# A graph network and a mixture of experts on one core: which engine copies the turned hidden rows out of PSUM

## The diff under test

The copies of the turned rows out of PSUM (three, of 128 x 512 each) go from ACT to DVE. On ACT they stood after the casts of the EARLY chunks and ahead of the tile's GELU. On DVE they are the first thing in a step, ahead of the low parts of the EARLY chunks and of the bias and normalization of the tile. In the first shared step this is behind DVE's part in the choice of slots and the tables. Their waits and their signals are the same.

```diff
--- before.py
+++ after.py
@@ -1712,14 +1712,6 @@
                     act.wait_ge(aggr_ok, j + 1)
                     nc.scalar.activation(std[:], mv[:, 1:2], ACT.Sqrt, bias=eps[:]).then_inc(std_ok, 1)
 
-                def copy_hidden(j, again):
-                    for b in range(3):
-                        act.wait_ge(h_turned, 3 * j + b + 1)
-                        if again:
-                            act.wait_ge(w2_used, j * KD)
-                        nc.scalar.copy(hT[:, 4 * b:4 * b + 4, :].rearrange("p k s -> p (k s)"),
-                                       bank[5 + b][:]).then_inc(hT_ok, 1)
-
                 def load_out_slots(j, again):
                     if again:
                         act.wait_ge(y_out, 16 * j)
@@ -1737,19 +1729,16 @@
                         g, g_next = group_of(act, j), group_of(act, j + 1)
                         with act.If(g_next - g == 1):
                             first_parts(g_next, EARLY, j + 1)
-                        copy_hidden(j - 1, again)
                         hidden(j)
                         copy_tokens(j + 1)
                         with act.If(g_next - g == 1):
                             first_parts(g_next, LATE, j + 1)
                     elif j + 1 == SHARED:
                         first_parts(1, EARLY, j + 1)
-                        copy_hidden(j - 1, again)
                         hidden(j)
                         copy_tokens(j + 1)
                         first_parts(1, LATE, j + 1)
                     else:
-                        copy_hidden(j - 1, again)
                         hidden(j)
                         copy_tokens(j + 1)
                     load_out_slots(j - 1, again)
@@ -1778,7 +1767,6 @@
                 end = final_tile(act)
                 with act.Fori(SHARED, end + 1) as j:
                     step(j, True)
-                copy_hidden(end, True)
                 load_out_slots(end, True)
                 act.wait_ge(out_idx_in, 16 * (end + 1))
                 act.sem_inc(go_act, 1)
@@ -1836,6 +1824,14 @@
                     dve.wait_ge(spread, 4 * j + 3)
                     nc.vector.scalar_tensor_tensor(out=h[:], in0=h[:], scalar=rstd[:, 0:1], in1=all_rows[:, 2 * FF:3 * FF],
                                                    op0=ALU.mult, op1=ALU.add).then_inc(hn_ok, 1)
+
+                def copy_hidden(j, again):
+                    for b in range(3):
+                        dve.wait_ge(h_turned, 3 * j + b + 1)
+                        if again:
+                            dve.wait_ge(w2_used, j * KD)
+                        nc.vector.tensor_copy(hT[:, 4 * b:4 * b + 4, :].rearrange("p k s -> p (k s)"),
+                                              bank[5 + b][:]).then_inc(hT_ok, 1)
 
                 def output(j, again, last=False):
                     dve.wait_ge(spread, 4 * (j + 1) + (1 if last else 4))
@@ -1978,6 +1974,7 @@
                     nc.vector.tensor_copy(first_i[:, :, 0], first_f[:]).then_inc(merged, 1)
 
                 def step(j, again):
+                    copy_hidden(j - 1, again)
                     if not isinstance(j, int):
                         g, g_next = group_of(dve, j), group_of(dve, j + 1)
                         with dve.If(g_next - g == 1):
@@ -2021,6 +2018,7 @@
                 end = final_tile(dve)
                 with dve.Fori(SHARED, end + 1) as j:
                     step(j, True)
+                copy_hidden(end, True)
                 output(end, True, last=True)
 
     weights.close()
```

## What the kernel has to compute

```python
T, D, X, FF, TOP = 625, 768, 16, 1536, 3
h = xf @ fc1_w[e] + fc1_b[e]              # (T, 768) @ (768, 1536)
h = gelu(h)
mu, var = h.mean(-1), h.var(-1)
h = (h - mu) * rsqrt(var + 1e-5) * ln_w[e] + ln_b[e]
y = h @ fc2_w[e] + fc2_b[e]               # (T, 1536) @ (1536, 768)
out += combine[:, e] * y                  # 1 for expert 0, the 3 best probabilities for the others
```

## Where the time went without the edit

| | |
|---|---|
| time, median of 3 runs | 2083.24 us (2082.63 to 2088.89) |
| the profiled execution's own time | 2097.78 us |
| its span | 2096.2 us |
| mean granted TensorE clock | 0.936 |
| PE busy | 1792.4 us (86%) |
| DVE busy | 1305.3 us (62%) |
| ACT busy | 822.1 us (39%) |
| POOL busy | 790.2 us (38%) |
| stretch 1655 to 1685 us: PE busy, clock, transfers | 30.00 us, 1.00, 315 GB/s |
| stretch 1685 to 1715 us: PE busy, clock, transfers | 26.08 us, 0.94, 274 GB/s |
| stretch 1560 to 1590 us: PE busy, clock, transfers | 30.00 us, 1.00, 106 GB/s |

### Profiler output for the unedited kernel

The page is one execution under the profiler, slowest core; times in us unless marked ns, Lnnn a source line. Parts: engine busy times, 40 slices in busy tenths (PEclk is TensorE's granted clock), DMA queues, the critical chain, the costliest instruction groups (busy, mean ns, idle before and its releaser), DMA issues. The chain is left out here.

```text
span 2096.2 us, 35463 instructions
## 1 busy us (share of the span) xinstructions
PE 1792.4 (86%) x8050; PEld 1317.7 (63%) x8051; DVE 1305.3 (62%) x1847; ACT 822.1 (39%) x1795; POOL 790.2 (38%) x848
## 2 busy tenths in 40 slices
PE   2788799999386799999966499999999998999997
PEld 1555577777376457777744376766776665667665
DVE  6985588888598334555544783656445756457562
ACT  4330367777364114333311232334323444335431
POOL 3320156666212005665641355333433332433332
PEclk9898899999688899999987689999999999999999
DMA  9500031111450302211112421677624788647753
GB/s 294 143 4 1 26 91 43 41 39 43 113 138 1 128 2 61 39 40 37 40 22 65 165 101 19 170 248 236 209 45 136 241 291 281 229 149 242 247 198 103
DMA packets 104999, 247.49 MB, mean 118 GB/s; under 512 B 37471, under 2 KB 38229, under 8 KB 104196
## 3 DMA queue, kind: packets, MB, share of 16 engines
q1 hardware_dynamic: 64850, 200.10, 29.4%
q10 hardware_dynamic: 18720, 28.09, 5.0%
q0 software_dynamic: 21376, 18.62, 4.6%
HBM read 219.62 MB, written 30.43 MB: 119 GB/s over the span
## 5 line engine op out<-in xcount | busy, mean ns | idle before, releaser
L1617 PE MATMUL psum<-w,work 128*128 128x384 f32 x1344 | 451.3, 494 | 19.7 <-ACT work L1720 19.7
L862 POOL DMA_INDIRECT logit_tab<-logit,idx x352 | 339.3, 964 | 244.2 <-issue 86.3
L1617 PEld LDWEIGHTS psum<-w,work 128*128 128x128 f32 x1344 | 257.0, 193 | 193.2 <-issue 31.2
L896 PE MATMUL psum<-fs_hi,pick 125*128 x704 | 250.2, 355 | 56.3 <-issue 28.4
L1291 DVE TENSOR_TENSOR w_lo<-w_in_rows,w_hi 128x1536 fp32r<-128x1536 f32 x96 | 196.8, 2079 | 109.8 <-ACT w_hi L1288 109.2
L896 PE MATMUL psum<-fd_hi,pick 125*128 x704 | 256.0, 364 | 0.0
L992 DVE SCALAR_TENSOR_TENSOR relu<-psum,attn_s 128x768 f32<-128x768 f32 x176 | 161.5, 955 | 139.8 <-PE psum L896 121.8
L896 PE MATMUL psum<-fd_lo,pick 125*128 x704 | 239.8, 341 | 0.0
L896 PE MATMUL psum<-fs_lo,pick 125*128 x704 | 239.4, 340 | 0.0
L1476 POOL PARTITION_BROADCAST all_rows<-row x112 | 198.4, 1771 | 99.0 <-DMA row<-in_L_ffn_ln_b 60.3
L1288 ACT CAST w_hi<-w_in_rows 128x1536 fp32r<-128x1536 f32 x96 | 138.7, 1481 | 179.2 <-DMA w_in_rows<-in_L_ffn_fc_w 171.6
(11 more groups left out here) (334 smaller groups left out, 2647.2 us busy)
## 6 DMA issues: line engine op xcount, KB each, us to landing
w_in_rows<-in_L_ffn_fc_w SPq DMA_DIRECT2D x96, 768.0 KB, 6.1
w<-in_L_ffn_fc_w SPq DMA_DIRECT2D x96, 768.0 KB, 5.1
rows<-row_tab ACTq DMA_DIRECT2D x92, 256.0 KB
logit_tab<-absent SPq DMA_DIRECT2D x5, 2187.5 KB
pair<-logit_tab SPq DMA_DIRECT2D x5, 2187.5 KB
logit_tab<-logit,idx POOLq DMA_INDIRECT x352
weights<-in_L_gnn_W1s SPq DMA_DIRECT2D x1, 2304.0 KB
weights<-in_L_gnn_W1d SPq DMA_DIRECT2D x1, 2304.0 KB
```

What stands on the lines that cost most here:

```text
L862: nc.gpsimd.indirect_dma_start(logit_tab[k], bass.IndirectOffsetOnAxis(ap=idx[:, u:u + 1], axis=0), logit[:, u, :], None).then_inc(scatter ...
L896: last = nc.tensor.matmul(psum[0:EB, to + lo:to + hi], pick[:, i, v, side * EB:(side + 1) * EB], parts[side][half][:, bass.ds(tiles[2 * (i ...
L1617: last = nc.tensor.matmul(bank[3 + b][:, 0:HALF], hT[:, c, :], w2[:, c, b * HALF:(b + 1) * HALF], start=(c == 0), stop=(c == KF - 1))
```

## Measured

Run time went down by 0.66%.

The changed kernel takes 2070.99 us (median of 5 runs, 2069.35 to 2075.35) against 2083.24 us before (median of 5 runs too, 2082.63 to 2088.89): 12.25 us less. The ratio, taken over all these runs and not from the two medians, is 0.9934 with a 95% interval of 0.9914 to 0.9953. The kernel is faster by about 0.66%, which is small and yet clear of the noise.

A forecast was written before the change was run, and what follows sets the result against it. TensorE was taken to bound the mixture part; -24 us from ended stalls and +9 us in the first shared tile gave -15 us, so 2083.2 becomes about 2068 us, range 2055 to 2081 (faster 0.84, same 0.09, slower 0.07).

The forecast's parts named there:

- TensorE bounds the mixture where the change acts, and stands still there only behind the third cast.: Mixture part: TensorE bounds it, idle only where copies queue behind ACT's late third cast, 19.7 us in 8 waits.
- the slow start of the second product, 1.8 us in five of eight tiles: Stalled tiles: 32 multiplications take 12.28 us against 10.48 at the lower clock; saving 5 x 1.8 us was claimed.
- The first shared step costs 9 us.: First shared tile: copies queue behind DVE's tables until 1252.8; second product 9 us later, 1.88 saved, 1.5 slower clock.
- 5 of the 29 us are given back: Tiles nearer 30 us apart: loads, already 315 GB/s, need nearly the whole transfer rate, so 5 us is taken back.
- The gain, 29 us, and 24 us net of that.: Tiles with late chunks: stall plus slow starts saved, 19.7 + 5 x 1.8 = about 29 us, entering the sum as -24.
- The copies run while DVE waits, and its low parts still end with the third chunk.: Tile shown: copies run about 1692 to 1694 while DVE awaits the second chunk; low parts still end near 1701.9.
- In tiles with early chunks in time the normalization starts about 3 us later, within its slack.: Tiles whose early chunks arrive in time: DVE's normalization starts about 3 us later, within its slack.

## Afterwards

### Why the prediction was right, and which terms were off

The change made the kernel faster, from 2083.24 to 2070.99 us. The cause is the order in one engine's queue: before, ACT worked off its casts of the next expert's early weight chunks first, and where the third chunk came late, the copies of the turned hidden rows stood behind it and TensorE behind them, 19.7 us in 8 tiles of the profiled execution. With the copies ahead of that cast there is no such wait left. That the order and not the engine does it is shown: with the copies left on ACT but put ahead of the casts the kernel took 2067.72 us beside 2091.27 us for the kernel before, the whole gain; with the copies on DVE but behind its low parts it took 2143.23 us. The gain is smaller with the copies on DVE, since in the first shared step they stand behind its tables, and that costs 9.1 us.

In the points below, the mixture part is the time from the first matmul of the first product to the end of the span of a profiled execution: 886.4 us before and 867.0 us after.

- *TensorE bounds the mixture where the change acts, and stands still there only behind the third cast.* Right. After the change no wait of TensorE is left from 1270 to 2035 us, and a tile takes 29.8 us where the disturbed one took 35.7. The Trainium skill, "PSUM — Partial Sum Buffer", section "Engine vs sequencer instructions", says that the queues of ScalarE, VectorE and GpSimd are strict FIFO. The trace agrees: before, ACT's first copy began at 1699.45, behind a cast that began at 1698.07, though its rows had been turned by 1692.1.

```profile
1699.45 1.55 ACT L1720 COPY work<-psum 128x512 f32<-128x512 f32 x3
```

- *What goes with the wait: the slow start of the second product, 1.8 us in five of eight tiles.* Right. Behind the waits of 3.92, 3.77, 2.30, 2.76 and 3.69 us the 32 multiplications took 12.2 to 12.3 us, behind the other three (1.66, 0.80 and 0.78 us) 10.58 us. The granted clock was 0.95 in the tile of 35.7 us, where TensorE stood idle for 3.92 us, and 1.00 in the same tile after; the 32 multiplications went from 12.28 to 10.49 us.
- *The first shared step costs 9 us.* Right. TensorE waited 10.39 us for DVE's first copy, but came to it about 1.2 us sooner in this execution, so that its second product started 9.2 us later (43.8 us behind the start of the mixture, and 34.6 with these copies on ACT). Its 48 multiplications took 17.95 us instead of 15.65, 2.3 us where 1.5 was forecast, and the wait of 1.88 us that followed was saved. With those copies back on ACT the mixture part fell from 867.0 to 857.9 us, so 9.1 us; with only those copies moved to DVE the kernel took 9.2 us more than the one before (ratio 1.0053, 1.0032 to 1.0075).
- *5 of the 29 us are given back, because the transfers need nearly the whole rate.* This step missed. The transfers went up to 343 GB/s in the 29.8 us of such a tile, and nothing was given back: in the routed tiles TensorE did not wait for tokens or weights once. With the copies of the first shared step on ACT and all others on DVE, the mixture part was the full 28.5 us shorter than in the trace before (857.9 against 886.4 us).
- *The gain, 29 us, and 24 us net of that.* The 29 us are right for the trace they were read from, where the gain was 28.5 us, and too high for the timed runs. There it is 19.5 us with only the first shared step's copies back on ACT (2071.76 against 2091.27 us), 23.6 us with all copies on ACT ahead of the casts (2067.72 us), and 12.25 + 9.1 = about 21 us by the change itself. The term was read off one execution, of 2097.78 us where the median is 2083.24. Another execution with the old order in the routed tiles, of 2093.94 us and the fastest of its kernel's nine, had 15.8 us of these waits and three slow starts, and without the 9.1 us of its first shared step it had a mixture part 21.7 us above 857.9. So the 5 us that were taken back for a wrong reason made up for most of what was counted too much, and 2068 us was near 2071 in part by luck.
- *The copies run while DVE waits, and its low parts still end with the third chunk.* Right in the main. In the tile of 29.8 us the copies ran from 1690.22 to 1692.11, ahead of the first low part, and the last low part ended 2.2 us behind the third cast (1698.32 and 1696.16), as before (1701.87 and 1699.54, 2.3 us). The wait that they fill ends, in the trace before, with the cast of the first early chunk (DVE's idle time of 5.66 us ended at 1693.58), and not with the second chunk, as the prediction has it.
- *In tiles with early chunks in time the normalization starts about 3 us later, within its slack.* Its slack held, its size was off. In one such tile DVE's bias started 5.6 us behind the second product (1670.74 and 1665.10), where before it had started 0.3 us behind (1666.53 and 1666.24), so 5.3 us later. All three low parts, 7.3 us, now stood behind the copies, where before the first had started at 1659.57 and the other two had run from 1662.23 to 1666.25. DVE split the next tokens until 1678.67 + 1.02 = 1679.69, and TensorE's next first product, which needs them, began at 1680.94: 1.25 us were left, about the 1 us that was forecast.
- *A term that the sum lacked.* At the very end DVE's copies stand behind its output of the tile before, and TensorE waits 1.3 us for them, where it did not wait with the copies on ACT.

Not settled: why the waits behind the casts differ between executions. They hang on when the third chunk lands; what moves that was not tried. That it lands late no longer matters: in the tile looked at, the third cast began 16.0 us behind the start of the first product before, 13.8 us after, and 16.3 us with the copies on ACT ahead of the casts, and in the last one TensorE waited for nothing and the tile took 29.8 us.

### What to carry to other kernels

Ask of every copy out of PSUM what stands ahead of it in its engine's queue, and put it ahead of work that waits for a transfer; that was worth 20 to 24 us in the timed runs here. Which engine does it made no difference in the traces, where the mixture part is 857.9 us either way. When the same copy moves to another engine, look at the first pass by itself: DVE had 19 us of tables there, and the copies behind them cost 9 us of that gain. And size a wait that hangs on the landing of a transfer from more than one execution, above all when the profiled one is slower than the median.

### What the runs showed of the hardware

- The three copies of 128 x 512 out of PSUM took 592 ns each on ACT (median, 572 to 609) and 682 ns each on DVE (678 to 693).
- DVE's low part of a chunk (128 x 1536, both inputs in SBUF) had a median of 1.76 us, but took up to 3.24 us in the changed kernel. In the tile shown of the kernel with the copies behind the low parts, the one of 3.23 us overlaps a GpSimd broadcast of 1.79 us that began 0.03 us ahead of it. The Trainium skill, "SBUF — State Buffer", section "Who interferes with whom", says that a DVE instruction with two SBUF inputs contends with a GpSimd instruction that reads SBUF. The trace is in line with that: 3.23 us is 1.47 us more than 1.76, not far from the 1.79 us of the broadcast. No run here isolates it.
- How long TensorE stood idle did not by itself decide whether it was slow afterwards. In the kernel before, a wait of 2.30 us was followed by 12.27 us for 32 multiplications. With only the first shared step's copies moved to DVE, waits of 2.66 and 2.13 us were followed by 10.58 us each, with a granted clock of 1.00 in the 2.4 us behind each. What decides it is open.

```profile
1769.77 12.27 PE L1617 MATMUL psum<-w,work 128*128 128x384 f32 x32 [2.30 <-ACT work L1720]
```

```profile
1956.27 10.58 PE L1617 MATMUL psum<-w,work 128*128 128x384 f32 x32 [2.66 <-ACT work L1720]
...
2018.34 10.58 PE L1617 MATMUL psum<-w,work 128*128 128x384 f32 x32 [2.13 <-ACT work L1720]
```

- The mean of the low parts rose from 2.08 to 2.24 us with the change, and DVE's idle time ahead of them fell from 109.8 to 23.8 us, as the rows of the two profiles, before and then after, show. Most of that idle time had been waiting for ACT's casts. DVE now waits in the same place for the turned rows, and neither wait holds up TensorE in the routed tiles:

```profile
L1291 DVE TENSOR_TENSOR w_lo<-w_in_rows,w_hi 128x1536 fp32r<-128x1536 f32 x96 | 196.8, 2079 | 109.8 <-ACT w_hi L1288 109.2
```

```profile
L1291 DVE TENSOR_TENSOR w_lo<-w_in_rows,w_hi 128x1536 fp32r<-128x1536 f32 x96 | 209.8, 2235 | 23.8 <-ACT w_hi L1288 16.2
```
